# Two routed tiles' first layers placed before the transposes of the next two tiles

## What was changed

The first step of the loop is written out ahead of it, in another order: the first layers of tiles 0 and 1 (group 0) come before the transposes of tiles 2 and 3 (group 1). The loop then starts at step 2. The other engines' programs are unchanged.

```diff
             shared_down(0, IC - 1)
             pe.wait_ge(w13_loaded, 16)
 
-            for p in range(1, GROUPS + 2):
+            for t in group(0):
+                first_layer(t)
+            for t in group(1):
+                turn_tokens(t)
+
+            for p in range(2, GROUPS + 2):
                 for t in group(p):
                     turn_tokens(t)
                 for t in group(p - 2):
```

## The computation

```python
x = x + tanh(g_xattn) * xattn(layernorm(x), ctx, ctx, Wc, bc)
h = layernorm(x)                                     # 2048 tokens, 512 wide
routing = softmax(h @ gate_w.T)                      # 16 experts
topw, sel = top_k(routing, 2)                        # normalized to sum 1
hmid = silu(h @ w1[e].T) * (h @ w3[e].T)             # 128 wide, for each chosen expert e
moe = sum over the two chosen e of topw * (hmid @ w2[e].T)
shared = sigmoid(h @ shared_gate_w.T) * (silu(h @ ws_gate.T) * (h @ ws_up.T) @ ws_down.T)
x = x + tanh(g_ffn) * (moe + shared)
```

## The kernel as it stood

| | before |
|---|---|
| median of 3 executions | 465.62 us (465.6 to 467.54) |
| profiled execution: its time, its span | 465.44 us, 463.7 us |
| TensorE (PE) busy | 423.1 us, 91% of the span |
| VectorE / ScalarE / GpSimd busy | 303.3 / 224.9 / 176.5 us |
| TensorE's share of the chain that ended last | 72% |
| mean granted TensorE clock | 0.989 of full speed |

### One profiled run, no edit

One profiled execution on the slowest core, in us unless ns is written; L12 is line 12 of the kernel. 1 busy time (PEld: TensorE's weight loads), 2 busy tenths in 40 slices (PEclk: granted clock), 3 DMA queues, 4 the chain that ended last, 5 costly groups with the idle time before them and its releaser, 6 DMA issues.

```text
span 463.7 us, 9342 instructions
## 1 busy us (share of the span) xinstructions
PE 423.1 (91%) x2917; PEld 281.2 (61%) x2917; DVE 303.3 (65%) x681; ACT 224.9 (49%) x774; POOL 176.5 (38%) x200
## 2 busy tenths in 40 slices
PE   2688998989989987999699999999999999999997
PEld 2455666666756753444355655556555488888885
DVE  3489989998999745992255555545555887856513
ACT  2869998899799813200044344433444633112211
POOL 3655767576757610003222332233300277730000
PEclk9989999999999999899899999999999999999999
DMA  6423475332220105926624554455442377830202
GB/s 185 144 62 88 143 249 166 93 109 71 69 82 33 48 24 204 448 97 237 283 66 163 179 167 145 151 181 174 145 116 94 114 239 238 285 122 0 90 0 90
DMA packets 27549, 64.84 MB, mean 140 GB/s; under 512 B 5104, under 2 KB 7152, under 8 KB 27248
## 3 DMA queue, kind: packets, MB, share of 16 engines
q1 hardware_dynamic: 21744, 45.40, 28.0%
q0 software_dynamic: 5760, 18.88, 13.7%
HBM read 45.39 MB, written 18.87 MB: 139 GB/s over the span
## 4 chain that ended last, share of the span: by engine, by line
PE 72%; DVE 12%; ACT 8%; issue 4%; DMA 2%; POOL 0%; DVEq 0%; ACTq 0%
PE bank L652 20%; PE bank L606 15%; PE bank L406 9%; PE bank L620 7%; ACT experts L711 6%; PE bank L447 5%; PE bank L464 3%; PE bank L515 2%; PE bank L499 2%; PE bank L452 2%; DMA gathered<-xn_dram,slot_token 2%; DVE experts L869 2%; PE bank L506 2%; DVE experts L882 1%; DVE oT_parts L887 1%
## 5 line engine op out<-in xcount | busy, mean ns | idle before, releaser
L711 ACT ACTIVATE experts<-bank,experts 128x128 f32<-128x128 f32 x256 | 91.7, 415 | 3.2 <-DVE experts L869 3.2
L385 POOL DMA_INDIRECT gathered<-xn_dram,slot_token x40 | 38.7, 966 | 127.2 <-PE bank L406 88.9
L347 POOL TENSOR_TENSOR experts<-experts 128x512 f32<-128x512 f32 x64 | 66.3, 1046 | 39.2 <-DVE experts L876 39.2
L406 PE MATMUL bank<-ident,experts 128*128 128x128 f32 x384 | 60.4, 289 | 19.0 <-DVE experts L864 9.5
L606 PE MATMUL bank<-experts,shared 128*64 x320 | 74.8, 388 | 0.1
L609 PE MATMUL bank<-xnT,shared 128*64 128x256 f32 x320 | 74.8, 387 | 0.0
L406 PEld LDWEIGHTS bank<-ident,experts 128*128 128x128 f32 x384 | 45.2, 146 | 40.3 <-DVE experts L864 12.9
L711 ACT ACTIVATION_READ_ACCUMULATOR experts<-bank,experts 128x1 f32 x256 | 65.7, 257 | 0.0
L652 PE MATMUL bank<-x_parts,ws_parts 128*128 128x512 f32 x264 | 61.7, 391 | 0.0
L606 PEld LDWEIGHTS bank<-experts,shared 128*64 128x64 f32 x320 | 42.8, 139 | 24.7 <-issue 4.8
L652 PEld LDWEIGHTS bank<-x_parts,ws_parts 128*128 128x128 f32 x264 | 49.6, 188 | 10.7 <-issue 0.5
(11 more groups left out here) (138 smaller groups left out, 729.0 us busy)
## 6 DMA issues: line engine op xcount, KB each, us to landing
y_dram<-shared SPq DMA_DIRECT2D x40, 256.0 KB, 2.4
xs<-x SPq DMA_DIRECT2D x16, 256.0 KB, 3.1
experts<-keys_t SPq DMA_DIRECT2D x64, 64.0 KB, 1.9
xn_dram<-experts SPq DMA_DIRECT2D x16, 256.0 KB, 3.2
experts<-w_t SPq DMA_DIRECT2D x1, 4096.0 KB, 12.9
out<-xs SPq DMA_DIRECT2D x16, 256.0 KB, 2.8
ws_down<-wc_t SPq DMA_DIRECT2D x1, 1024.0 KB, 7.4
experts<-ctx SPq DMA_DIRECT2D x4, 256.0 KB, 4.1
```

The source lines that it names most:

```text
L347: pool.tensor_tensor(p4, p4, s4, ALU.mult).then_inc(normed[j], 1)
L385: pool.indirect_dma_start(gathered[:, t % RING, :], None, xn_dram, bass.IndirectOffsetOnAxis(ap=slot_token[:, t:t + 1].bitcast(U32), axis= ...
L406: last = pe.transpose(dst[:, c * P:(c + 1) * P], src[:, c * P:(c + 1) * P], ident[:, :])
L711: last = nc.scalar.activation(probs[:, h * P:(h + 1) * P], bank[j][:, g * P:(g + 1) * P], ACT.Exp, bias=neg_max[:, h:h + 1], accum_out=row ...
```

## On the chip

The edit hardly moved the run time (-0.29%).

With the change the kernel takes 464.44 us (median of 17 runs) against 465.68 us for the kernel before in the same comparison (17 runs): a ratio of 0.9971, interval 0.9959 to 0.9982, or about 1.35 us less (the medians differ by 1.24 us). The forecast was 464.0 us, in a range of 462.1 to 465.4.

The account below looks back on a forecast made before the run. TensorE was taken to bound the kernel from here to the end. First layers starting 3.2 us earlier, less 1.7 us of clock loss, gave a 1.5 us gain: 464.0 us, range 462.1 to 465.4.

Parts of the forecast that it names:

- The filled hole: In TensorE's 3.67 us idle before tile 3's gather lands, the first layers of tiles 0 and 1 run, about 3.5 us.
- The new wait: TensorE waits some 2.5 us for tile 5, whose gather starts near 228.05 and takes 3.4 to 3.8 us to land.
- the lead: The first layers of tiles 2 and 3 start near 232.7 instead of 235.89, some 3.2 us earlier.
- The clock: Behind TensorE's wait for tile 5, about half the granted clock loses 1.7 us, so the gain shrinks to 1.5 us.
- the other outcome: Behind TensorE's wait for tile 5 the clock holds and all 3.2 us stay (462.4 us).
- The fear that later gathers of the ring would fall behind too: Three-buffer ring: tile 5's late gather delays later ones, second wait and slow clock, about 467.5 us; slower by over 0.5%: 0.05.

## Review

### Why the prediction was right

The forecast was a small gain, to 464.0 us, because a long wait for a gather would be filled and a shorter one would come in its place. Measured was 464.44 us, a ratio of 0.9971 (0.9959 to 0.9982).

**Main cause.** The change exchanges waits of TensorE. Before, it idled 3.67 us ahead of tile 3's transposes. After, the first layers of tiles 0 and 1 run there, but the transposes of tile 2 come later, and they free the buffer that the gather of tile 5 overwrites; so TensorE waits 2.27 us for tile 5. From the transposes of tile 0 to the first second layer TensorE's idle time is 21.09 - 16.12 = 4.97 us before and 19.73 - 15.96 = 3.77 us after: 1.20 us of the 1.36 us by which the stretch is shorter. With only the transposes of tile 2 put back in their old place the kernel took 460.57 us, and that stretch 16.82 us: the late release, with the slow clock behind its wait, took most of what the filled hole could have given. The busy time in that stretch (its length, then TensorE's first; the granted clock stands third from the end), of the kernel before, of the kernel after, and with tile 2 put back:

```profile
218.30:239.39 21.09, 16.12 (x99) 9.47 (x99) 5.92 (x12) 4.64 (x10) 5.78 (x6) 0.92 0.57 226
```

```profile
219.19:238.92 19.73, 15.96 (x100) 9.55 (x100) 5.92 (x12) 4.64 (x10) 5.67 (x6) 0.91 0.62 240
```

```profile
218.59:235.41 16.82, 14.60 (x100) 8.86 (x100) 5.93 (x12) 4.75 (x10) 5.78 (x6) 1.00 0.73 287
```

**The filled hole: right, a little early.** The first layers of tiles 0 and 1 were to start near 223.6 us and take 3.5 us. Counted from the transposes of tile 0 they started 0.3 us later than that, and TensorE idled 1.16 us ahead of them; their sixteen pairs of matmuls took 3.6 us.

**The new wait: right, the lead 0.3 us short.** Forecast was a start of tile 5's gather 0.27 us after tile 2's transposes, 3.4 to 3.8 us to land and a wait of some 2.5 us; measured were 0.26, 3.36 and 2.27 us. The first layers of tiles 2 and 3 were to start some 3.2 us earlier. Counted from tile 0's transposes they started at 17.59 us before and 14.68 us after, 2.9 us earlier. Of these, roughly 1.2 us are idle time saved and 1.7 us the slow clock, which before the change stood ahead of this point.

**The clock: right.** The loss of 1.7 us was to move behind the new wait and so take back half of that lead. It did: 1.72 us lost before, 1.70 us after. With the wait filled by matmuls of no use the clock stayed at 1.00: in the kernel after, the way from tile 5's transposes to the second layer fell by 1.64 us, and in the kernel before, filled the same way, the stretch fell by 1.45 us. The loss therefore cancels between the two kernels, and the difference of their idle time is what remains. The Trainium skill, page "TensorE: Matmul & The Clock Gate", section "HAM oscillation — how this bites in real kernels", tells of a kernel in which the work behind each wait for a transfer starts at half clock. The traces agree for two waits for a gather, with 0.56 granted behind the 3.67 us wait and 0.50 behind the 2.27 us wait, and not for a third: behind the 1.12 us wait that is left with tile 2 put back, the clock stayed at 1.00. The forecast rested on the old wait itself and on one shorter one, a wait of 2.38 us at the router that was followed by slow matmuls. In one of the seven profiles, that of the kernel with tile 2 put back, this same router wait was followed by full clock. So the half clock behind the new wait was likely and not certain, and the forecast allowed for that only by naming the other outcome (462.4 us).

**What was not foreseen.** The gather could have been released early. The prediction worked out the cost of the late release of tile 5's gather and did not ask what a move of tile 3's transposes alone would do. The fear that later gathers of the ring would fall behind too did not come true: up to 350 us the trace after has no wait of TensorE for a gather but the one for tile 5.

### What to carry to other kernels

Before work is moved ahead of an instruction that waits, ask what that instruction releases: a consumer that frees a ring buffer also starts a later load. Here one step that was already able to run (tile 2's transposes) was pushed back together with the one that waited (tile 3's), and moving only the latter gave 460.57 us instead of 464.44 us. Moving the clock's slow stretch won nothing here, as both of its places lay ahead of the same second layers; its time came back where the wait was filled with matmuls (1.64 and 1.45 us) or shrank to 1.12 us.

### What the runs showed of the hardware

- The same wait does not always cost clock. At the router TensorE waits 2.38 us in each of the seven profiles, and fifteen short and eight long matmuls follow. In the kernel after they took 1.81 and 4.22 us; in the kernel with tile 2 put back, 1.01 and 3.60 us, at full clock; in the kernel before, 1.01 and 5.29 us. Six profiles show the slow clock there, one does not. First the kernel after, then the one with tile 2 put back; the last row of each is VectorE's work on what the short matmuls count:

```profile
186.00 0.39 PE L557 MATMUL bank<-experts,strict_upper 128*128 128x256 bf16 x1 [2.38 <-DVE experts L1011]
...
186.18 1.81 PE L561 MATMUL bank<-experts,ones_bf 128*128 128x240 bf16 x15
...
188.01 4.22 PE L506 MATMUL bank<-xnT,ws_up 128*128 128x512 f32 x8
...
188.25 0.42 DVE L1028 TENSOR_REDUCE experts<-bank 128x16 f32<-128x256 f32 x1 [1.54 <-PE bank L563]
```

```profile
186.35 0.28 PE L557 MATMUL bank<-experts,strict_upper 128*128 128x256 bf16 x1 [2.38 <-DVE experts L1011]
...
186.47 1.01 PE L561 MATMUL bank<-experts,ones_bf 128*128 128x240 bf16 x15
...
187.44 3.60 PE L506 MATMUL bank<-xnT,ws_up 128*128 128x512 f32 x8
...
187.64 0.42 DVE L1028 TENSOR_REDUCE experts<-bank 128x16 f32<-128x256 f32 x1 [0.57 <-PE bank L563]
```

- Where the slow clock falls decides what it costs. In the kernel before it struck only the eight long matmuls at the router, and VectorE waited 0.57 us, as long as at full clock:

```profile
187.35 0.42 DVE L1023 TENSOR_REDUCE experts<-bank 128x16 f32<-128x256 f32 x1 [0.57 <-PE bank L563]
```

In the profile after it struck the short ones too, VectorE waited 1.54 us, and the routed tiles' work, which needs VectorE's result, came 0.9 us later. This is the 0.9 us by which the stretch starts later there. It lies in a part that the change leaves alone, so it belongs to the profiled execution and not to the change.

- A gather that starts beside a large load lands late. Started during the 4 MB load, and behind two gathers that had not landed, the gather of tile 5 took 4.6 us in the kernel before and 6.01 us with tile 2 put back; started after them, 3.36 us. No run here parts the load from the gathers ahead. The Trainium skill, page "DMA: Bandwidth & Descriptors", section "Issuing engines are not separate DMA queues", says that transfers issued by different engines run on the same 16 DMA engines and interleave. These times agree with it.
